# Local attention pairs: diagonal blocks by one VectorE transpose and GpSimd copies, and another order of the norm groups at the change of sequences

### Which function is being tuned?

```python
h = _L0_tok_ref(x, ...)                                  # six layers
h = h + _L0_attn_ref(_layernorm(h, axis=-1), ...)        # the change lies here
h = h + _L0_ffn_ref(_layernorm(h, axis=-1), ...)         # experts

# in _L0_attn_ref, local heads: each bucket looks at itself and its two neighbours
dots = jnp.einsum('bnie,bnje->bnij', blq, blk)
dots = jnp.where(bq_k[:, :, None, :] == -1.0, neg, dots)
attn = jax.nn.softmax(dots, axis=-1)
local_out = jnp.einsum('bnij,bnje->bnie', attn, blv).reshape(b, lh, t, dh)
# sorted heads: each bucket looks at itself and at a mixture of all buckets
R = jax.nn.softmax(jax.nn.relu(jnp.einsum('bud,bdv->buv', feats, W)), axis=-1)
bk_r = jnp.einsum('buv,bvtd->butd', R, bk)
bv_r = jnp.einsum('buv,bvtd->butd', R, bv)
```

### What was edited?

In local pairs VectorE turns a whole unit in one instruction into six unused blocks of `p_diag`, and GpSimd copies its four bands of rows to the diagonal, each copy after the one before. ScalarE's read of the scores two units on waits for the turn in place of the diagonal. GpSimd clears the six blocks before the sorted pairs use them. At the change of sequences the routes are read ahead of the roots, groups 1 and 2 are handled together and ahead of the attended values, and the halves of group 3 come earlier.

```diff
+        def spread_probabilities(i, u):
+            k = units_before(i) + u
+            pool.wait_ge(p_turned, local_units_before(i) + u + 1)
+            if k >= 2:
+                pool.wait_ge(pv_done, k - 1)
...
+            for j in range(BT):
+                rows = slice(j * BK, (j + 1) * BK)
+                if j:
+                    pool.wait_ge(p_spread, (local_units_before(i) + u) * (BT - 1) + j)
+                ins = pool.tensor_copy(p_diag[rows, u % 2, 0:24, rows], p_turned_at(u)[rows].rearrange("p (n q) -> p n q", q=BK))
+                ins.then_inc(p_spread if j < BT - 1 else p_ready, 1)
...
+        for u in range(4):
+            spread_probabilities(0, u)
         for i in range(1, N):
+            if is_local(i - 1):
+                pool.wait_ge(p_ready, units_before(i))
             if i + 1 < N:
                 split_weights(i + 1)
+            if is_local(i):
+                spread_probabilities(i, 0)
+                spread_probabilities(i, 1)
+                pool.wait_ge(p_ready, units_before(i) + 2)
             split_out_weights(i)
+            if is_local(i):
+                spread_probabilities(i, 2)
+                spread_probabilities(i, 3)
+            if is_local(i) and not is_local(i + 1):
+                pool.wait_ge(p_ready, units_before(i + 1))
+                pool.memset(p_diag[:, :, 24:30, :], 0.0).then_inc(p_cleared, 1)
...
# ScalarE, read_scores
-            if k >= 2:
+            if k >= 2 and (is_local(i) and u >= 2 or is_local(i - 1) and u < 2 and i):
+                act.wait_ge(p_turned, local_units_before(i) + u - 1)
+            elif k >= 2:
                 act.wait_ge(p_ready, k - 1)
...
# ScalarE, steps 6 and 7
+                read_routes(n)
                 if before_switch(i):
                     root_next(1)
+                    root_next(2)
+                read_mixed_keys(n)
+                if before_switch(i):
                     normalise_next(1)
-                read_mixed(n)
+                read_mixed_values(n)
                 if before_switch(i):
+                    normalise_next(2)
                     high_next(1)
-                    root_next(2)
-                    normalise_next(2)
+                    high_next(2)
                     read_attended(i)
-                    high_next(2)
                     root_next(3)
                     normalise_next(3)
                     continue
             elif nxt < N:
+                high_next(3)
                 exponent(i, 1)
-                high_next(3)
...
# TensorE, back_next and step 6
             elif g == 3:
                 pe.wait_ge(y_summed, SG + 2)
+                pe.wait_ge(xn_ready, SG + 3)
...
                 if before_switch(i):
                     back_next(1)
+                    back_next(2)
                 mix(nxt)
                 if before_switch(i):
                     forward_next(1)
-                    back_next(2)
+                    forward_next(2)
...
             attend(i, (0, 1))
             if before_switch(i):
-                forward_next(2)
                 back_next(3)
...
# VectorE, probabilities
+            if local:
+                if u >= 2:
+                    dve.wait_ge(p_ready, k - 1)
...
+                dve.transpose(p_turned_at(u), scratch[:, u % 2, 0:2 * T * W]).then_inc(p_turned, 1)
+                return
             if k >= 2:
                 dve.wait_ge(pv_done, k - 1)
+            if is_local(i - 1):
+                dve.wait_ge(p_cleared, i // PAIRS + 1)
...
# VectorE, steps 6 and 7
+            if switches(i):
+                low_next(3)
             less_maximum(i, 1)
...
             if before_switch(i):
                 statistics_next(0)
-            if switches(i):
-                low_next(3)
             probabilities(i, 0)
...
             if before_switch(i):
                 low_next(0)
                 statistics_next(1)
+                statistics_next(2)
             probabilities(i, 1)
             if before_switch(i):
                 low_next(1)
-                statistics_next(2)
+                low_next(2)
                 low_attended(i)
-                low_next(2)
                 statistics_next(3)
                 continue
```

More of the change, by code:

```diff
@@ L773, in attention @@
     s_norm_done = sem("s_norm_done")
+    p_turned = sem("p_turned")
+    p_cleared = sem("p_cleared")
+    p_spread = sem("p_spread")
     p_ready = sem("p_ready")
@@ L840, in features_in, with local_units_before, p_turned_at @@
         return tensor[:, at:at + 2, :]
+    def local_units_before(i):
+        return sum(UNITS[True] for k in range(i) if is_local(k))
+    def p_turned_at(u):
+        return p_diag[:, u % 2, 24:30, :].rearrange("p a b -> p (a b)")
     def with_values(i):
@@ L969, in split_value_weights @@
                                ALU.subtract).then_inc(wv_ready, 1)
+        def spread_probabilities(i, u):
[3 more added lines that the diff above has]
+                pool.wait_ge(pv_done, k - 1)
+            if u in (1, 3):
+                pool.wait_ge(p_ready, k)
+            elif i == 0:
+                pool.wait_ge(*((wv_ready, 2) if u == 0 else (p_ready, k)))
+            else:
+                pool.wait_ge(*((w_ready, i + 2) if u == 0 else (wo_ready, i + 1)))
+            for j in range(BT):
[4 more added lines that the diff above has]
+                ins.then_inc(p_spread if j < BT - 1 else p_ready, 1)
         steps = [0]
@@ L1070, in sorting_exponent, with read_routes @@
             act.activation(r_log[:], r_log[:], ACT.Exp, bias=r_small[:, 1:2], accum_out=r_small[:, 2:3]).then_inc(r_exp_done, 1)
-        def read_mixed(n):
+        def read_routes(n):
             act.wait_ge(r_turned, n + 1)
@@ L1077, in read_mixed, with read_mixed_keys @@
             ins.then_inc(r_ready, 1)
+        def read_mixed_keys(n):
             for at in range(4):
@@ L1082, in read_mixed, with read_mixed_values @@
                                quad[:, at, :].rearrange("p (m u) -> p m u", u=NB), ACT.Copy).then_inc(mix_read, 1)
+        def read_mixed_values(n):
             for at in range(4):
@@ L1574, in probabilities @@
             dve.wait_ge(s_norm_done, k + 1)
+            if local:
+                if u >= 2:
+                    dve.wait_ge(p_ready, k - 1)
+                elif i % PAIRS:
+                    dve.wait_ge(p_ready, k - 1)
+                elif i:
+                    dve.wait_ge(pv_done, k - 1)
+                else:
+                    dve.wait_ge(pads_ready, 1)
+                dve.transpose(p_turned_at(u), scratch[:, u % 2, 0:2 * T * W]).then_inc(p_turned, 1)
+                return
             if k >= 2:
                 dve.wait_ge(pv_done, k - 1)
+            if is_local(i - 1):
+                dve.wait_ge(p_cleared, i // PAIRS + 1)
             for j in range(BT):
```

### What does the profiler show before the change?

How to read it: one execution, slowest core, us unless ns; L and a number is a source line. 1 busy time by engine, 2 the same in 40 slices (tenths; PEclk the granted TensorE clock), 3 DMA queues, 4 the chain that set the end, 5 groups by cost and what they waited for, 6 DMA issues and landing times. The chain is left out here.

```text
span 2969.3 us, 54588 instructions
## 1 busy us (share of the span) xinstructions
PE 2748.7 (93%) x21122; PEld 2381.2 (80%) x21122; DVE 1926.3 (65%) x3116; ACT 1484.6 (50%) x2446; POOL 611.9 (21%) x524
## 2 busy tenths in 40 slices
PE   5899999999999999994889987889997999999997
PEld 4788888888888888884677777778776888899997
DVE  3577777777777777776666756855756433445452
ACT  1565665655665655663345554445553333445542
POOL 5011111111111111112100100100102153144543
PEclk7999999999999999996999998999996799999998
DMA  6200000000000000000422222323232121233432
GB/s 158 72 11 11 8 11 11 11 11 11 7 11 11 11 11 11 7 4 10 128 88 97 85 90 79 87 86 109 72 117 80 43 44 34 47 94 93 93 90 26
DMA packets 137935, 154.16 MB, mean 52 GB/s; under 512 B 10871, under 2 KB 113246, under 8 KB 134200
## 3 DMA queue, kind: packets, MB, share of 16 engines
q1 hardware_dynamic: 115232, 128.97, 14.2%
q0 software_dynamic: 16560, 16.89, 4.0%
q10 hardware_dynamic: 5992, 6.12, 0.7%
HBM read 99.52 MB, written 57.70 MB: 53 GB/s over the span
## 5 line engine op out<-in xcount | busy, mean ns | idle before, releaser
L309 ACT ACTIVATE t_h<-t_ps_h,t_b 128x512 f32<-128x512 f32 x384 | 266.0, 693 | 473.7 <-issue 393.5
L584 DVE TENSOR_TENSOR t_h_lo<-t_h,t_h_hi 128x512 fp32r<-128x512 f32 x384 | 265.5, 691 | 137.1 <-ACT t_h_hi L310 136.1
L423 PE MATMUL t_ps_h<-t_a_hi,t_w_hi 128*128 128x512 f32 x768 | 313.8, 409 | 12.4 <-ACT t_h_hi L310 10.6
L424 PE MATMUL t_ps_h<-t_a_hi,t_w_lo 128*128 128x512 f32 x768 | 301.2, 392 | 0.0
L436 PE MATMUL t_ps_y<-t_h_hi,t_w_hi 128*128 128x512 f32 x768 | 300.1, 391 | 0.0
L437 PE MATMUL t_ps_y<-t_h_hi,t_w_lo 128*128 128x512 f32 x768 | 299.4, 390 | 0.0
L310 ACT ACTIVATE t_h_hi<-t_ps_h,t_b 128x512 fp32r<-128x512 f32 x384 | 264.3, 688 | 0.0
L2057 PE MATMUL e_ps<-e_f_hi,e_w_hi 128*128 (+2 forms) x704 | 251.6, 357 | 0.0
L2059 PE MATMUL e_ps<-e_f_hi,e_w_lo 128*128 (+2 forms) x704 | 249.0, 354 | 0.0
L2058 PE MATMUL e_ps<-e_f_lo,e_w_hi 128*128 (+2 forms) x704 | 249.0, 354 | 0.0
L428 PE MATMUL t_ps_h<-t_a_lo,t_w_hi 128*128 128x512 f32 x768 | 237.4, 390 | 0.0
(11 more groups left out here) (291 smaller groups left out, 6707.0 us busy)
## 6 DMA issues: line engine op xcount, KB each, us to landing
e_w_stage<-in_we SPq DMA_DIRECT2D x64, 384.0 KB, 3.1
a_v_by_tile<-a_own_rows SPq DMA_DIRECT2D x40, 512.0 KB, 5.5
a_own_rows<-a_v_two SPq DMA_DIRECT2D x16, 1024.0 KB, 7.0
t_w_stage<-in_wf SPq DMA_DIRECT2D x56, 256.0 KB, 2.6
a_mixed_rows<-a_k_bk SPq DMA_DIRECT2D x12, 1024.0 KB, 4.7
a_v_by_tile<-a_mixed_rows SPq DMA_DIRECT2D x24, 512.0 KB, 7.8
rows_for<-t_fill ACTq DMA_DIRECT2D x5, 910.0 KB
e_xr<-rows_for SPq DMA_DIRECT2D x7, 650.0 KB
```

Source lines behind the costliest of these rows:

```text
L309: act.activation(h32[:, m % 2, :], ps_h[:, m % 2, :], ACT.Relu, bias=b1[:, l, m:m + 1])
L423: pe.matmul(ps_h[:, m % 2, :], w1(w_hi, par, kc, m), a_hi[:, b, kc, :], start=(kc == 0), stop=False)
L424: pe.matmul(ps_h[:, m % 2, :], w1(w_lo, par, kc, m), a_hi[:, b, kc, :], start=False, stop=False)
L584: dve.tensor_tensor(h_lo[:, m, :], h32[:, m % 2, :], h_hi[:, m, :].bitcast(F32), ALU.subtract).then_inc(h_lo_ready, 1)
```

### How long did it take before?

| | before |
|---|---|
| median of three runs | 2970.58 us (2968.49 to 2973.5) |
| the profiled execution's own time | 2971.07 us |
| its span in the profile | 2969.3 us |
| TensorE busy | 2748.7 us, 93% |
| VectorE busy | 1926.3 us, 65% |
| ScalarE busy | 1484.6 us, 50% |
| GpSimd busy | 611.9 us, 21% |

### What was predicted before the run?

TensorE was taken as the bound, idle around the attention only in named waits. About 11 us less at the switch of sequences and 5 us more in the local pairs made 6 us less: 2964 us, range 2951 to 2976.

### What happened to the run time?

New time over old: 0.9968, so close to no change.

| | before | after |
|---|---|---|
| median time (12 runs each, same chips) | 2970.62 us (2967.38 to 2975.34) | 2963.69 us (2954.26 to 2965.1) |
| ratio after to before | | 0.9968, 95% interval 0.9959 to 0.9976 |
| profiled execution: its own time, span | 2971.07, 2969.3 us | 2964.35, 2962.6 us |

The change makes the kernel faster: 6.9 us between the medians, 9.5 us (7.1 to 12.2) by the ratio and its interval. First the head of the page after (busy us, share of the span, instructions of each engine).

The account below looks back on a forecast made before the run.

Parts of the forecast that it names:

- The change of sequences: At the switch of sequences, reordered norm-group work was to shorten TensorE's waits of 8.1, 4.6 and 3.6 us: about 11 us less.
- The 4.6 us for the routes: At the switch of sequences, TensorE's wait for the routes; reading them before square roots and normalising was to save some.
- The third group's normalising as a price: At the switch of sequences, the third norm group must be normalised before attention can begin; no separate size given.
- The local pairs: In the local attention, one transpose and four chained GpSimd copies replace four VectorE transposes: about 5 us more in all.
- The chain itself: In each local unit, product to diagonal blocks was to take about 5.4 us instead of 3.9, at 1.1 us a copy.
- Freed VectorE time: In the local pairs, 2.9 us of VectorE freed in each of 16 units, but VectorE there is held by ScalarE.
- the wait for the blocks of probabilities: TensorE's wait in the local pairs, 9.9 us in all, was to grow 1 to 2 us in each of four pairs.
- The strongest way to the other side: In local pairs, VectorE slows GpSimd: 3.2 us a copy, 14 us a unit, ending near 3000 us; no separate chance given.

### Why was the prediction right, and which term was too large?

The time was forecast at 2964 us and came out at 2963.69 us (before 2970.62 us). The main cause of the gain is the order of the norm groups at the change of sequences: with that order alone, and the local pairs as before, the kernel took 0.996 of the time before (0.9947 to 0.9974), 11.9 us less.

That the time came out within 0.3 us of the forecast is partly luck. The order gave what was forecast for it, but the local pairs, forecast at about 5 us more, cost at most 1.8 us by themselves, so the two parts add up to about 13 us less. The whole gave 6.9 us between the medians and 9.5 us (7.1 to 12.2) by the ratio. The intervals overlap, so it stays open whether the local part costs something when it stands beside the new order.

- **The change of sequences, forecast as about 11 us less.** Right in size, and in mechanism for the two larger gains. The forecast took most of the 8.1 us that TensorE waited for the low half of the last norm group, most of the 3.6 us before the output projection, and some of the 4.6 us for the routes. Moving the fourth group's high half ahead of an exponential and its low half ahead of a maximum, and nothing else, took the 8.1 us wait to 2.8 us and the time to 0.9976 of before, 7.1 us less. The rest of the order without these two moves gave 0.9984, 4.8 us less; there the routes' wait fell to 0.5 us and the wait before the output projection was gone. The two add up to the 11.9 us of the whole. The 4.6 us for the routes, of which some was forecast as gain, brought nothing up to the attention, as the third point says: what was gained lies behind it.
- **Not forecast: TensorE's granted clock.** In the trace after it was 0.95 in place of 0.68 in the output projection and 0.87 in place of 0.80 in the projection of the values (means of stretches that run in part at the lower of its two levels), and these two stretches took 2.5 and 0.9 us less for the same work. That the shorter waits brought this is not shown. In the three traces of kernels that change the local pairs alone, and so keep the order of before, the output projection took 7.1 to 8.3 us at 0.79 to 1.00, against 9.5 us before and 7.1 us after; so this stretch differs as much between traces of the same order. The projection of the values took 13.5 to 13.6 us at 0.84 to 0.85 there, and 13.2 us at 0.88 in the trace that has the new order but still the wait of 8.1 us in front of it. Over the whole kernel TensorE's busy time fell by 0.7 us only.
- **The third group's normalising as a price.** The forecast said that the attention of the pair before the change would have to wait for it. From that pair's first scores to its attention it was 50.7 us before and 52.8 us after, 2 us more; the wait for the routes fell from 4.6 to 0.5 us, but ahead of the attention there are now waits of 2.5 us for the mixed keys and 1.6 us for the normalised rows (before, a wait of 1.8 us for normalised rows stood behind the attention). Behind it the wait in front of the second unit's scores grew from 1.7 to 3.2 us. These are in the 11.9 us already.
- **The local pairs, forecast as about 5 us more.** This is the term that was mis-sized. With the change in the local pairs alone, and the order of before, the kernel took 0.9997 of the time before (0.9988 to 1.0006), between 3.6 us less and 1.8 us more. The chain itself was sized well: 5.1 us from the start of the turn to the end of the four copies, forecast 5.4 us; a copy took 0.82 us and the next began 0.27 us behind it, where the forecast had 1.1 us a copy and nothing between. Freed VectorE time was worth nothing by itself, as forecast: the third unit's sum waited 11.35 us for its exponential in place of 5.93 us. The step that failed is that the wait for the blocks of probabilities, 9.9 us in all, would grow by 1 to 2 us in each of four pairs and that this would be the cost: it grew by 11.0 us, to 20.9 us, twice as much as forecast, but it was not the only wait there. Before, the attention also waited 8.1 us for ScalarE's read of the scores two units on, which stood behind the diagonal; the change lets that read go after the turn, and it no longer came last anywhere. Together the two waits were 18.0 us before and 20.9 us after, and 20.0 to 21.3 us in three other traces with unchanged local pairs. With the same, and the read put back behind the copies as it stood behind the diagonal before, the kernel took 1.002 of the time before (1.0009 to 1.003), 5.9 us more, with 30.0 us of these waits. That is about what the forecast had for the local pairs: it fits a change without the earlier read.
- **That the chain of copies ends last** was shown by taking it away: with the change in the local pairs alone and one copy of four the kernel took 14.2 us less than with all four. The waits fell by 9.8 us, from 21.0 to 11.2 us; TensorE's busy time in the local pairs fell by another 6.1 us at a higher granted clock, and why the clock rose is open, since three quarters of the blocks then held other numbers.
- **The strongest way to the other side,** GpSimd copies of 3.2 us each, did not come. The copies took 0.82 us in the middle and 1.44 us at most. The cast that it was scaled from, 1.06 us for 256 elements, is a mean of 13 casts that took between 0.39 and 2.72 us before.

What stays open is the last 3 us of the local part. The stretches of the two local pairs of each sequence, four pairs in all, add up to 243.6 to 246.1 us in four traces without the copies and to 247.3 and 249.4 us in two with them, while the timed runs show no difference; single traces of the same local code differ by up to 3.8 us in the first sequence, so the traces don't settle it.

### What carries over to other kernels?

When a change moves work off a busy engine, list every wait that the old instruction ended, and not only that of the consumer: here the copies lengthened one wait by 11 us and an earlier release took away another of 8.1 us. Where the busy engine itself waits for another, as VectorE did here for ScalarE's exponential, work moved off it pays only if the chain from producer to consumer gets shorter, and one turn with four copies in a row (5.1 us) was longer than four transposes (3.9 us). At a change of phase, look in each engine's order for instructions that the bottleneck waits for and that stand behind others that it doesn't yet need: two such moves gave 7.1 us here without removing any work.

### What did the runs show of the hardware?

A VectorE transpose of 768 elements took 0.98 us on 128 partitions and 0.97 us on 32: its time went with the elements of a partition (1024 elements took 1.25 and 1.24 us), so four bands cost four times one whole unit.

VectorE's product slowed down while GpSimd copied. The 16 products of the local pairs took 0.96 us on average before, 1.21 us with four copies a unit and 0.96 us again with one. In the timeline of the second local pair after, the first product stands ahead of the copies, the second falls into them, and so do the transpose and the reduction behind it:

```profile
1488.01 0.96 DVE L1630 TENSOR_TENSOR a_scratch<-a_scratch,a_s_small 128x768 f32<-128x768 f32 x1
...
1491.08 1.46 DVE L1630 TENSOR_TENSOR a_scratch<-a_scratch,a_s_small 128x768 f32<-128x768 f32 x1
1492.58 0.98 DVE L1641 STREAM_TRANSPOSE a_p_diag<-a_scratch 128x768 f32<-128x768 f32 x1
1493.48 0.91 DVE L1617 TENSOR_REDUCE a_s_small<-a_scratch 128x8 f32<-128x768 f32 x1
```

The copies of that time, and those that met the next subtractions, on GpSimd:

```profile
1490.04 4.08 POOL L997 COPY a_p_diag<-a_p_diag 32x768 f32<-32x768 f32 x4 [21.96 <-DVE a_p_diag L1641]
1494.27 4.69 POOL L997 COPY a_p_diag<-a_p_diag 32x768 f32<-32x768 f32 x4 [0.15 <-POOL a_p_diag L997]
```

The product took 0.5 us longer, and the second four copies 0.6 us longer than the first. Reductions with one input (0.91 us here, 0.91 to 0.95 us elsewhere) and transposes (0.98 us) were not lengthened by copies running beside them. The Trainium skill's page "GPSIMD Engine Reference", section "1. Specifications", says that GpSimd and VectorE contend for their way to SBUF where a VectorE instruction has two inputs in SBUF; the product is such an instruction, and the trace agrees with its 0.96 and 1.46 us.
